# Finishing the last expert's rows by slot: gather, add, norm and scatter behind the stores of the other rows

**Profiler page.** One profiled execution on the slowest core, in us unless ns is written; L12 is line 12 of the kernel. 1 busy time (PEld: TensorE's weight loads), 2 busy tenths in 40 slices (PEclk: granted clock), 3 DMA queues, 4 the chain that ended last, 5 costly groups with the idle time before them and its releaser, 6 DMA issues. The chain is left out here.

```text
span 956.1 us, 23195 instructions
## 1 busy us (share of the span) xinstructions
PE 840.6 (88%) x8838; PEld 693.9 (73%) x8838; DVE 617.8 (65%) x1405; ACT 478.6 (50%) x991; POOL 256.1 (27%) x323
## 2 busy tenths in 40 slices
PE   5999999999899999998999889889888828999970
PEld 4777787777567777766777778776666728999960
DVE  2576767777567777777555425678765784666626
ACT  2443343444377777766964334544653212545425
POOL 1256545212112222223000000013231131565444
PEclk9999999999999999999999989999988767999995
DMA  8500000000000000001466344443222200747429
GB/s 310 172 18 17 16 16 17 22 16 2 1 1 2 1 1 1 2 1 56 133 184 189 96 115 108 118 122 133 89 89 89 88 20 23 214 132 210 123 36 344
DMA packets 76429, 79.56 MB, mean 83 GB/s; under 512 B 22592, under 2 KB 66496, under 8 KB 75968
## 3 DMA queue, kind: packets, MB, share of 16 engines
q1 hardware_dynamic: 71376, 72.36, 24.3%
q0 software_dynamic: 3968, 5.25, 3.1%
q10 hardware_dynamic: 1008, 0.91, 0.3%
HBM read 50.71 MB, written 27.79 MB: 82 GB/s over the span
## 5 line engine op out<-in xcount | busy, mean ns | idle before, releaser
L713 DVE TENSOR_TENSOR r_prob<-r_pS,const 128x512 f32<-128x512 f32 x128 | 79.4, 682 | 37.1 <-PE r_pS L540 37.1
L1087 DVE SCALAR_TENSOR_TENSOR f_gl<-att_res,small_first,f_gh 128x512 fp32r<-128x512 f32 x64 | 47.3, 747 | 35.7 <-ACT f_gh L1012 33.4
L941 PE MATMUL f_pY<-wpjT,f_gh 128*128 128x256 f32 x256 | 65.4, 290 | 0.4 <-DVE f_gl L1087 0.4
L942 PE MATMUL f_pY<-wpjT,f_gl 128*128 128x256 f32 x256 | 62.7, 279 | 0.0
L1347 PEld LDWEIGHTS q_bank<-q_xT,att_res 128*64 128x64 f32 x1024 | 57.2, 140 | 7.2 <-issue 4.2
L2500 ACT ACTIVATE e_hh<-e_pH 128x320 fp32r<-128x320 f32 x64 | 26.2, 434 | 70.3 <-PE e_pH L2425 70.0
L1347 PE MATMUL q_bank<-q_xT,att_res 128*64 128x128 f32 x1024 | 60.8, 279 | 0.0
L2386 POOL DMA_INDIRECT sum_dram<-e_yo,y_id x24 | 43.1, 1796 | 64.4 <-ACT e_yo L2519 49.0
L941 PEld LDWEIGHTS f_pY<-wpjT,f_gh 128*128 128x128 f32 x256 | 48.1, 188 | 15.9 <-issue 13.4
L1006 ACT ACTIVATE att_res<-f_pH 128x512 f32<-128x512 f32 x64 | 38.1, 595 | 38.5 <-PE f_pH L926 37.8
L837 POOL TENSOR_SCALAR t_ey<-t_es 128x8 f32<-128x8 f32 x4 | 0.8, 203 | 197.6 <-ACT t_sqrow L1903 197.6
(11 more groups left out here) (302 smaller groups left out, 2370.5 us busy)
## 6 DMA issues: line engine op xcount, KB each, us to landing
kv_dram<-att_res SPq DMA_DIRECT2D x32, 256.0 KB, 3.6
t_ring<-kv_dram SPq DMA_DIRECT2D x128, 64.0 KB, 2.3
wi<-L_ffn_wi SPq DMA_DIRECT2D x8, 1024.0 KB, 5.1
wo<-L_ffn_wo SPq DMA_DIRECT2D x8, 1024.0 KB, 7.6
x_res<-L_attn_x SPq DMA_DIRECT2D x8, 512.0 KB, 5.1
q_dram<-att_res SPq DMA_DIRECT2D x8, 512.0 KB, 3.0
t_q<-q_dram SPq DMA_DIRECT2D x64, 64.0 KB, 2.8
x_dram<-x_res SPq DMA_DIRECT2D x8, 512.0 KB, 3.0
```

The lines of the kernel that those rows point to most:

```text
L713: dve.tensor_tensor(prob[t % 2][:, r, :, :], pS[r][:, :, :], dec[:, r, :, :], ALU.mult)\
L941: pe.matmul(out, gh[c % 4][:, cols], net.wpjT[:, c, :], start=(c == 0 and t % 2 == 0), stop=False, skip_group_check=True)
L942: mm = pe.matmul(out, gl[c % 4][:, cols], net.wpjT[:, c, :], start=False, stop=(c == NH - 1), skip_group_check=True)
L1087: dve.scalar_tensor_tensor(out=gl[c % 4][:, :], in0=g[c][:, :], scalar=net.lnw[:, c:c + 1], in1=gh[c % 4][:, :], op0=ALU.mult, op1=ALU.sub ...
```

**Old kernel.**

| What | Value |
|---|---|
| time, median of 3 runs | 958.89 us (956.13 to 960.4) |
| the profiled execution's own time | 957.79 us |
| its span | 956.1 us |
| PE, DVE, ACT, POOL busy, share of the span | 88%, 65%, 50%, 27% |
| PE busy in 930.20 to 956.10 us | 0.00 us |
| DMA in 920.00 to 926.00 us: share, GB/s | 0.23, 27 |
| DMA in 934.00 to 938.00 us | 1.09, 353 |
| DMA in 942.00 to 948.00 us | 1.09, 376 |
| DMA in 952.00 to 956.10 us | 0.78, 263 |

**Reference program.**

```python
def _layernorm(x, axis=-1, eps=1e-05):
    m = jnp.mean(x, axis=axis, keepdims=True)
    v = jnp.var(x, axis=axis, keepdims=True)
    return (x - m) / jnp.sqrt(v + eps)

# NUM_GROUPS = 2, EXPERT_CAPACITY = 160, NUM_SELECTED = 2, 8 experts
expert_in = jnp.einsum('gtec,gth->egch', dispatch, x)
h = jax.nn.relu(jnp.einsum('egch,ehf->egcf', expert_in, wi))
expert_out = jnp.einsum('egcf,efh->egch', h, wo)
y = jnp.einsum('gtec,egch->gth', combine, expert_out)
...
x = _layernorm(x + _L1_ffn_ref(x, ...), axis=-1)   # x is (8, 512, 256) float32
```

**Change tried.** The loads of the sums wait for the rows of all experts but the last (number 7). GpSimd gathers the 320 rows of the sums that belong to the last expert into `late`, by the indices with which the expert fetched its inputs. VectorE adds `yo` to them, measures them (two tiles ahead of batch 0, the third behind it) and norms them behind all other rows. The 32 tiles are loaded, normed and stored without the last expert's part, and GpSimd then scatters the 320 finished rows over the stored ones: the first tile of slots behind the stores of batches 0 to 3, the second and third behind those of batches 4 to 7. A wait of VectorE for its own step counts one more, because of a memset.

```diff
+    late, late_stats, late_mean_var, late_root = ph.sb("late", [P, 3, DIM]), ph.sb("late_stats", [P, 3, 6]), ph.sb("late_mean_var", [P, 3, 2]), ph.sb("late_root", [P, 3])
+    out_by_token = net.out.rearrange("b t d -> (b t) d")
+    LATE = EXPERTS - 1
...
     @block.sync
-        for p in two:
-            sp.wait_ge(stored[p].sem, stored[p].after(48 * EXPERTS // 2))
+        sp.wait_ge(stored[1].sem, stored[1].after(48 * (EXPERTS // 2 - 1)))
+        sp.wait_ge(stored[0].sem, stored[0].after(48 * EXPERTS // 2))
         for b in range(BATCH):
             sp.dma_start(net.x_res[:, of(b), :], sum_rows[b]).then_inc(sum_in[b].sem, 16)
         for b in range(BATCH):
...
-            sp.dma_start(out_rows[b], net.att_res[:, of(b), :]).then_inc(out_stored.sem, 16)
-        sp.wait_ge(out_stored.sem, out_stored.after(16 * BATCH))
+            sp.dma_start(out_rows[b], net.att_res[:, of(b), :]).then_inc(out_stored[2 * b // BATCH].sem, 16)
+        for half in two:
+            sp.wait_ge(out_stored[half].sem, out_stored[half].after(8 * BATCH))
+        sp.wait_ge(late_out.sem, late_out.after(48))
...
     @block.gpsimd
             if e:
                 pool.wait_ge(stored[1 - e % 2].sem, stored[1 - e % 2].after(48 * ((e + 1) // 2)))
                 pool.sem_inc(yo_free.sem, 1)
-            for r in range(3):
-                send_rows(e, r)
+            if e < LATE:
+                for r in range(3):
+                    send_rows(e, r)
+        for r, (_, n) in enumerate(RTILES):
+            pool.indirect_dma_start(late[0:n, r, :], None, net.sum_dram[:, :],
+                                    bass.IndirectOffsetOnAxis(ap=net.x_id[0:n, r, LATE:LATE + 1], axis=0),
+                                    bounds_check=TOKENS - 1, oob_is_err=False).then_inc(late_in.sem, 16)
         steps = Steps(pool_step.sem)
         for b in range(BATCH):
             pool.wait_ge(mean_var_ready.sem, mean_var_ready.after(b + 1))
             rstd_of(pool, steps, root[:, of(b)], mean_var[:, of(b), 1], LN_EPS, net).then_inc(root_ready.sem, 1)
+        pool.wait_ge(late_measured.sem, late_measured.after(1))
+        rstd_of(pool, steps, late_root[:, :], late_mean_var[:, :, 1], LN_EPS, net).then_inc(late_rooted.sem, 1)
+        pool.wait_ge(late_made.sem, late_made.after(1))
+        for r, (_, n) in enumerate(RTILES):
+
+            if r < 2:
+                pool.wait_ge(out_stored[r].sem, out_stored[r].after(8 * BATCH))
+            pool.indirect_dma_start(out_by_token[:, :], bass.IndirectOffsetOnAxis(ap=net.y_id[0:n, r, LATE:LATE + 1], axis=0),
+                                    late[0:n, r, :], None, bounds_check=TOKENS - 1, oob_is_err=False).then_inc(late_out.sem, 16)
...
     @block.vector
-            dve.wait_ge(step.sem, step.after(e + 1))
+            dve.wait_ge(step.sem, step.after(e + 2))
...
+        dve.memset(late_mean_var[:, :, :], 1.0).then_inc(step.sem, 1)
...
+        def add_late(r):
+            n = RTILES[r][1]
+            if r == 1:
+                dve.wait_ge(d_dve.sem, d_dve.after(EXPERTS))
+            else:
+                dve.wait_ge(d_act.sem, d_act.after(2 * LATE + 1 + r // 2))
+            dve.tensor_tensor(late[0:n, r, :], late[0:n, r, :], yo[LATE % 2][0:n, r, :], ALU.add).then_inc(steps.sem, 1)
+            dve.wait_ge(steps.sem, steps.done(1))
+            return dve.bn_stats(late_stats[0:n, r, :], late[0:n, r, :])
+
+        def measure_late():
+            add_late(2).then_inc(steps.sem, 1)
+            dve.wait_ge(steps.sem, steps.done(1))
+            for r, (_, n) in enumerate(RTILES):
+                ins = dve.bn_aggr(late_mean_var[0:n, r, :], late_stats[0:n, r, :])
+            ins.then_inc(late_measured.sem, 1)
+
+        def norm_late():
+            dve.wait_ge(late_rooted.sem, late_rooted.after(1))
+            for r, (_, n) in enumerate(RTILES):
+                ins = dve.tensor_scalar(late[0:n, r, :], late[0:n, r, :], late_mean_var[0:n, r, 0:1], late_root[0:n, r:r + 1], ALU.subtract, ALU.mult)
+            ins.then_inc(late_made.sem, 1)
...
+        dve.wait_ge(late_in.sem, late_in.after(48))
+        add_late(0)
+        add_late(1)
         for b in range(BATCH):
             measure(b)
             if b:
                 shifts(b - 1)
+            if b == 0:
+                measure_late()
         norm_rest(BATCH - 2)
         shifts(BATCH - 1)
         norm_rest(BATCH - 1)
+        norm_late()
```

More of the change, by code:

```diff
@@ L2322, in experts_and_sum @@
     sum_in = [ph.sig(f"sum_in{b}") for b in range(BATCH)]
-    mean_var_ready, root_ready, shift_ready, normed, rest_normed, out_stored, pool_step, dve_step = (
-        ph.sig(n) for n in ("mean_var_ready", "root_ready", "shift_ready", "normed", "rest_normed", "out_stored", "pool_step", "dve_step"))
+    mean_var_ready, root_ready, shift_ready, normed, rest_normed, pool_step, dve_step = (
+        ph.sig(n) for n in ("mean_var_ready", "root_ready", "shift_ready", "normed", "rest_normed", "pool_step", "dve_step"))
+    out_stored = [ph.sig(f"out_stored{i}") for i in two]
     sum_rows = net.sum_dram.rearrange("(b t p) d -> b p t d", p=P, t=TPB)
     out_rows = net.out.rearrange("b (t p) d -> b p t d", p=P)
+    late, late_stats, late_mean_var, late_root = ph.sb("late", [P, 3, DIM]), ph.sb("late_stats", [P, 3, 6]), ph.sb("late_mean_var", [P, 3, 2]), ph.sb("late_root", [P, 3])
+    late_in, late_measured, late_rooted, late_made, late_out = (ph.sig(n) for n in ("late_in", "late_measured", "late_rooted", "late_made", "late_out"))
+    out_by_token = net.out.rearrange("b t d -> (b t) d")
+    LATE = EXPERTS - 1
     def of(b):
```

**Effect.** The edit cost 0.55% of the run time.

| | before | after |
|---|---|---|
| time, median of 20 runs of each | 956.72 us | 959.97 us |
| ratio after / before | | 1.0055, 95% interval 1.0036 to 1.0074 |
| span of the profiled execution | 956.1 us | 957.2 us |
| start of the last expert's third scaling (ScalarE, 64 rows) | 925.68 us | 920.78 us |
| from there to the end of the span | 30.4 us | 36.4 us |

The account below looks back on a forecast made before the run. The end was taken as bound by a chain of the last scatter, first load, VectorE's statistics, ScalarE's norms and the stores. Terms 5.0 - 2.1 - 1.0 = +1.9 us gave 961 us, range 955 to 967 us.

Parts of the forecast that it names:

- head start of the loads: At the kernel's end: loads of the sums wait only for expert 6's scatters and are freed 10.2 us earlier.
- How much of it reaches the statistics: VectorE, before batch 0: after waiting for three gathers and adding late rows, the first batch's statistics come 3.7 us earlier.
- the gathers' landing beside the loads: GpSimd's last gather: issued at 924.3 us, landed 2.8 us later at 927.1 us, 928.6 us with competition from the loads.
- 1.5 us for competition: Estimated extra time for the last gather to land because it competes with the loads, moving it to 928.6 us.
- The prediction's rival: Gathers queue behind the 4 MB of loads, land at 932 us, VectorE gains nothing; about 964.5 us; slower had chance 0.35.
- The third late tile: Measured by VectorE behind batch 0, it costs 1.6 us, so ScalarE's norms start and end only 2.1 us earlier.
- Stores without loads beside them land 1 us sooner: At the last stores: no longer sharing the queues with loads gains an estimated 1 us more.
- The scatters behind the last store: Second and third scatters wait for the last store: 0.75 us to start, 1.1, 0.3, then 2.8 us to landing, 5.0 us.
- The sum: Net change at the kernel's end: 5.0 us of scatters, less 2.1 us at ScalarE and 1.0 us at the stores, +1.9 us.

**Why the prediction held in its range and missed the cause of the slowdown.**

**The outcome and its main cause.** The change made the kernel 0.55% slower (0.36% to 0.74%), about 5 us, because three scatters of GpSimd, and then GpSimd's DRAIN, the instruction with which the engine ends its work, were put behind the last store, and because hardly anything of the head start of the loads reached that store. With the three scatters left out, and all else of the change kept, the kernel took 0.9994 of the time before (0.9969 to 1.0020), and the stretch from the last expert's third scaling (ScalarE's last work on the expert results) to the end fell from 36.4 to 29.3 us, under the 30.4 us of the kernel before. So the scatters and what follows them cost 7.1 us, and the head start repaid only 1.1 us.

**The figure and the odds.** The prediction said 961 us, counted as 1.9 us over a base of 958.89 us, with 955 to 967 us as the range, and held no change within 0.5% the likeliest case (0.53, slower 0.35). The time after was 959.97 us. The base, over more runs, was 956.72 us, 2.2 us lower. The loss was larger than forecast: 3.3 us by the medians, 5.3 us by the ratio and 6.0 us at the end of the two traces. So the figure came out close by luck, a base too high against a loss too low. By the ratio, what happened was not the likeliest case, if narrowly; by the medians (0.34%) it was.

**The head start of the loads: right.** It said that the loads would start 10.2 us earlier, freed by the seventh expert's rows. They started 10.1 us earlier.

**How much of it reaches the statistics: right in kind, too large.** It said that VectorE would wait for the gathers, and that 3.7 us would be left at the first statistics. 2.3 us were left. The term that was mis-sized is the gathers' landing beside the loads, set at 2.8 us and 1.5 us for competition: the last gather took 6.6 us, 2.3 us more. It was issued 0.7 us sooner than forecast, which made up for a part. The 1.5 us had no row behind it. With the loads held back until the gathers were in, it took 2.7 us. The Trainium skill, page "DMA: Bandwidth & Descriptors", section "Queues, rings and completion order", says that each DMA engine takes turns between queues a packet at a time. By that rule the gathers are slowed by the loads without having to wait for the end of them, and the traces agree: 6.6 us against 2.7 us, while the loads kept the DMA engines busy until about 930 us, some 5 us past the gathers' landing. The load that was issued 0.4 us ahead of the last gather, at 918.3 us, landed some 2 us behind it (9.1 us from issue to landing). The prediction's rival, in which the gathers land only behind all 4 MB of loads, is thereby refuted.

**The third late tile, 1.6 us between batch 0 and the norms: right in kind, 0.5 us too large.** The lead was 2.3 us at the first statistics and 1.2 us at the first norm, so it cost 1.1 us. The norms then kept their pace, 12.88 us for 26 tiles in both traces, and the lead of 1.2 us went unchanged to the last store's issue.

**Stores without loads beside them land 1 us sooner: wrong.** The last store took 4.57 us from issue to landing after the change and 4.5 us before. The forecast had overlooked that no load ran beside it before either: the last of the loads was issued at 935.8 us and had landed 9.0 us later, by 944.8 us, and the last store was issued at 951.1 us. The earlier stores did land sooner (their median fell from 4.5 to 2.9 us), but only the last one counts. After the change the last store still takes 4.6 us against that median of 2.9 us. In both kernels it is issued 0.5 us behind the one ahead of it, because ScalarE and VectorE finish the last two batches together; that the two stores slow each other down was not tried.

**The scatters behind the last store, 5.0 us: right as far as it went.** The last of them landed 4.4 us after the last store.

**What was left out: GpSimd's DRAIN.** The sum ended at the landing of the last scatter, plus what the kernel before has behind its stores. The block doesn't end there. GpSimd runs a DRAIN that ends some 4 us after its last instruction. Before, it ended at 953.8 us, ahead of the stores' landing at 955.6 us, and cost nothing. After, GpSimd's last instruction is the last thing issued, so the DRAIN ended at 956.8 us, 2.9 us past the landing. With one 128x1 memset in place of the scatters, behind the same waits, the kernel still took 1.0034 of the time before (1.0007 to 1.0062): the stretch was 33.9 us against 29.3 us with nothing there, and 4.1 us of the difference was the DRAIN; the rest was a gather that landed later.

The sum, as predicted: -3.1 for the head start and the stores, +5.0 for the scatters, +1.9 us. As the traces have it: -1.1, +4.4, and +2.7 for the end behind the landing, +6.0 us.

**Where the head start went.** Of 10.1 us VectorE lost most by waiting for the gathers ahead of batch 0. With that wait and the late additions moved behind the fourth of the eight batches, the first statistics started 6.9 us earlier, the stretch was 31.3 us instead of 36.4 us, and the time 1.0023 of the kernel before (0.9999 to 1.0046) instead of 1.0055. Even so it is not faster: the 6.3 us by which the last store then lands earlier are taken back by the scatters and the DRAIN.

**What to carry to other kernels.**

Before giving an engine work that runs last, read when that engine's own DRAIN ends now and move it by as much as its last instruction moves: it may be hidden today, and the trace of the kernel before already shows it. A head start at the loads is worth what reaches the last store, so put a wait for a second, slower stream behind the work that doesn't need it, and price a gather that runs beside bulk loads from a trace in which both run. Where single runs scatter by 1% from stages that are not touched, compare the stretch from a fixed instruction to the end in each trace, and let the timed ratio confirm it.

**What the runs showed of the hardware.**

GpSimd's DRAIN at the end of the last block ended 4.0 to 4.2 us after GpSimd's last instruction in all six kernels: 4.0 us before the change, after a 1.05 us power of 128x4; 4.0 us with the scatters left out; 4.0 us behind the memset; and 4.2 us behind a scatter, in the changed kernel, with the additions behind batch 3, and with the loads behind the gathers. So all but 0.2 us of it came without a scatter under way. The first DRAIN of GpSimd in these traces, at the end of an earlier block, lasted 1.5 us; why the last needs 4 us was not tried and stays open.

The other engines end sooner. In the changed kernel ScalarE's last DRAIN ran from 943.9 us for 1.05 us and VectorE's from 945.0 us for 1.08 us, and both ended within 0.1 us of the engine's last instruction (944.95 and 946.01 us). Whether the end would be shorter with another engine's work last was not tried.
